# A causal-attention and spectral-mixing block: squares and centring change engine at the start, the last batch takes the order of the others

## The chip, the cores and the metric

One core of a Trainium2 chip runs the whole kernel. Five engines work side by side and meet only at semaphores: TensorE (PE), VectorE (DVE), ScalarE (ACT), GpSimd (POOL) and SyncE (SP), which issues the DMAs. The metric is the device time of one execution in microseconds (us): the median of 3 runs of the kernel before is 583.01, the lowest 581.13, the highest 584.76. The trace shown here is one more execution, which took 580.59; its span from the first to the last instruction is 578.9.

## The reference

Input: tokens x, 8 batches of 512 tokens with 128 features, fp32 throughout. The block is

```
x = x + layernorm(attention(layernorm(x)))
x = x + layernorm(spectral(layernorm(x)))
```

`attention`: an RMS norm with a weight; projections to 16 query heads, 8 key heads and 8 value heads of 64 features; every query and key vector divided by its own L2 norm and multiplied by a learned gain; scores of each pair of query heads with one key head, through `tanh(s/50)*50` and times 1/8; a causal mask; softmax; the product with the values; an output projection back to 128 features. `spectral`: FFT over the features, a product with a sparse complex matrix, the real part of the inverse FFT, plus a bias. That is linear, so the kernel folds it into one 128x128 matrix `mix` and one bias row.

## The kernel before, in words

**Tiling.** A batch is four tiles of 128 tokens. The eight key heads go in four pairs (`PAIRS`); a pair is two units (`UN` = 8 units in a batch), a unit being two key heads with one query head each. The transposed scores of a unit (keys in partitions, queries along the row) come in three pieces (u = 0, 1, 2) of two 512-column banks. Only blocks on or below the causal diagonal are computed: key tile j meets queries from j*128 on.

**One unit.** PE writes scores (L402); ACT takes the tanh into `prob` (L697) and then one exponential over all 2,560 columns (L703); POOL zeroes the upper triangles of the diagonal blocks with four selects (L821); PE multiplies with the values into `acc` (L420). There are 4 `prob` buffers, used by the units in turn.

**Denominators.** DVE adds the four key tiles of a unit's probabilities into `p_sum` with three adds (L1007, L1010, L1012, function `sums`). When both units of a pair are summed, PE adds over the partitions with `pick` (L441): 16 products of 128 columns, each into its own 32 columns of the array, two matmul instructions each in fp32, so 32. DVE takes the reciprocal (L1018, `invert`). SP stores it to memory (`store_den`, L250), waits for it, and spreads it over the partitions with four DMAs (`spread_den`, L261), two for each half g. DVE weighs the value products with it (`weigh`, L1037, two halves, then one add of the two, L1045). `acc` has one half for each g, so the value products of a pair, `values(b, k)`, wait for the weighing of the pair before (`og_done`).

**Norms.** For the L2 norms ACT squares the projections (L662), PE sums the squares of two pairs at once (`sum_squares`, L379), DVE bounds the sums from below (`floor_squares`, L954) and takes inverse square roots by twelve short steps (`inverse_norms`, L971 to L982). SP stores them (`store_norms`, L274) and spreads them to `scale` (`spread_norms`, L284); DVE multiplies keys and queries with them (`normalize`, L992, L994). Scores of a pair wait for its `normalize`.

**Order.** Each engine's queue is written out by hand, and an engine runs its queue strictly in order. A batch b is `iteration(b, ...)` on every engine, four pairs i each. In PE's queue a pair is: four score pieces with `beside` between the second and the third (the next batch's projections, the output projection of the batch before, the mixing of two batches before), the value products of the pair before (`values_of_pair`), the last two score pieces, the denominators of the pair before. So batch b's values and denominators run one pair late. In the last batch (b = 7, `prep` false, nothing left to project) the two are swapped: denominators ahead of the last two score pieces, value products behind them. There, DVE likewise has `invert` ahead of `normalize`. SP's queue of a batch begins with the reciprocal of the batch before's third pair, then stores the norms for pairs 2 and 3 (`store_norms(b, 1)`, waiting for DVE's twelve steps), waits for the spread to land, spreads the norms, loads tokens, and only then stores the reciprocal of the batch before's last pair (`store_den(p, 3)`).

**Two shared banks.** Everything but scores and value products goes through two PSUM banks in the fixed sequence of `bank_sequence`: a writer waits until the use two places earlier has been copied out.

**Start and end.** Ahead of the first batch, batch 0's projections run with all their copies on ACT. The squares of pairs 0 and 2 are DVE multiplies (L950), those of pairs 1 and 3 POOL multiplies (L853); batch 1's tokens are centred on POOL (L809, after the factors of L794). The squared sums of pairs 2 and 3 are formed on PE before the token transposes of batch 1 and so before the first scores. Behind the last batch come a tail of x1's transposes, the mixing, twelve transposes that only keep PE busy (`last_warm`), the value products of the last two units with the last denominators between them, the spread of the last reciprocal by matmul instead of DMA (`last_fan`, L514), the output projection in halves, and the last norms.

Of the kernel before, what the change touches and what calls it, by code (L numbers as in the profile page):

```python
# [46 lines left out]
def bank_sequence():  # L47
# [4 lines left out]
    uses += [("v", 0, t) for t in range(T)] + [("ssq", 0, 1), ("xT", 1)]  # L52
# [32 lines left out]
def build(nc, x, norm_w, wq, wkv, wout, q_gamma, k_gamma, w_real, w_imag, bias, dft, out):  # L85
# [3 lines left out]
    with ctx:  # L89
# [117 lines left out]
        def _(sp):  # L207
# [83 lines left out]
            def iteration(b, par, post, late, prep, ahead):  # L291
# [4 lines left out]
                store_norms(b, 1)  # L296
                if post:
                    spread_landed(p, 2)
                spread_norms(b, 2)
# [4 lines left out]
                if post:  # L304
                    store_den(p, 3)
                    spread_den(p, 3)
                    spread_landed(p, 3)
                spread_norms(b, 3)
# [33 lines left out]
        def _(pe):  # L342
# [83 lines left out]
            def denominators(b, i):  # L426


                q = UN * b + G * i
# [3 lines left out]
                for t in range(T):  # L433
                    for g in range(G):
                        for h in range(2):
# [3 lines left out]
                            else:  # L439
                                src = p_sum[(q + g) % S_BUFS][:, h, (t - 1) * P:t * P]  # L440
                            mm = pe.matmul(bank_of(*use)[rows, 0:P], pick[:, t, :], src, start=(t == 0),  # L441
                                           stop=(t == T - 1))
                mm.then_inc(written(*use)[0], 1)
# [96 lines left out]
            def beside(b, i, post, late, prep, ahead):  # L540


                p, nb = b - 1, b + 1
                if prep:
                    project(nb, i)
# [33 lines left out]
            def iteration(b, par, post, late, prep, ahead):  # L579
                p, nb = b - 1, b + 1  # L580
                for i in range(PAIRS):
# [5 lines left out]
                    if prep:  # L587
                        values_of_pair(b, i, post)
                    elif i >= 1:
                        denominators(b, i - 1)  # L590
                    else:
                        denominators(p, PAIRS - 1)
                    scores(b, i, 1, 1)
                    scores(b, i, 1, 2)
                    if not prep:
                        values_of_pair(b, i, post)
                    elif i >= 1:
# [22 lines left out]
            for i in range(2):  # L620
                pe.wait_ge(first_sq[i], 2)
            sum_squares(("ssq", 0, 1), (0, 1))
# [6 lines left out]
            denominators(B - 1, PAIRS - 1)  # L629
# [10 lines left out]
        def _(act):  # L640
# [107 lines left out]
            for i in range(PAIRS):  # L748
                p_copy(0, i, range(3))
            v_copy(0, range(T))  # L750
            token_copy(1)
            batches(iteration)
# [14 lines left out]
        def _(gp):  # L767
# [80 lines left out]
            def first_squares(i):  # L848
                for k in (1, 2):
                    wait(gp, *copied("pj", 0, i, k))  # L850
                if i == 3:
                    wait(gp, *written("ssq", 0, 0))
                gp.tensor_tensor(sq[1][:], raw[i][:], raw[i][:], ALU.mult).then_inc(first_sq[1], 1)  # L853

            rstd(0, 0, EPS_RMS_LN)
            first_squares(1)
            rstd(0, 1, EPS_RMS_LN)
            center_tokens(1)
            first_squares(3)
# [9 lines left out]
        def _(ve):  # L869
            def center_first():  # L870
                wait(ve, rs_done[0], 1)
# [157 lines left out]
            def weigh(b, i, groups=range(G)):  # L1029
# [8 lines left out]
                if G - 1 not in groups:  # L1038
                    return
# [201 lines left out]
```

## Time and profile before

| | |
|---|---|
| median of 3 runs (lowest, highest) | 583.01 us (581.13, 584.76) |
| the profiled execution, and its span | 580.59 us, 578.9 us |
| mean granted PE clock | 0.981 of full speed |
| busy: PE, DVE, ACT, POOL | 541.7, 438.5, 432.0, 198.6 us |
| share of the chain that ended last | PE 56%, DVE 18%, ACT 7%, issue 6%, DMA 3%, POOL 2% |
| adds of `sums`, mean of one: L1007, L1010, L1012 | 938, 704, 453 ns, 64 of each |
| selects L821, mean of one | 506 ns, 256 of them |
| square on ACT L662, mean of one | 1,494 ns, 28 of them |
| spread of a reciprocal, issue to landing | 3.2 us (median) |
| spread of norms, issue to landing | 5.1 us (median) |

How to read it: an engine is busy while one of its instructions runs, whether or not it is late; a busy PE is not PE at its peak. The chain is followed back from the last instruction to what released each step. The start of the kernel lies in the first 45 us, and the last batch begins with PE's scores at 490.47 us.

### The profile page before, as it was taken

What the parts mean: (1) busy time and instruction counts of PE and PEld (TensorE: products, weight loads), DVE (VectorE), ACT (ScalarE), POOL (GpSimd) and SP (SyncE); (2) the same over time, 40 slices, a digit from 0 to 9 for tenths busy, and PEclk for the clock granted to TensorE, in tenths of its full rate; (3) what the DMA queues carried; (4) which work ended last, traced back from release to release, by engine and by line L of the source; (5) the groups of instructions that cost most, each with busy time, mean ns of one, the idle gap of its engine ahead of it and who ended that gap; (6) DMA issues with size and microseconds to landing.
All of it is one profiled execution on the core that took longest, in us unless ns stands there. A gap on an engine that the chain in (4) does not pass through costs nothing.

```text
span 578.9 us, 12053 instructions
## 1 busy us (share of the span) xinstructions
PE 541.7 (94%) x4555; PEld 299.7 (52%) x4555; DVE 438.5 (76%) x1017; ACT 432.0 (75%) x448; POOL 198.6 (34%) x383
## 2 busy tenths in 40 slices
PE   6788999999999999999999999999999999949993
PEld 4343555456454655456455645455454655526462
DVE  4786657886786778768986778859885788839976
ACT  2359888887889788987888788986988877853820
POOL 2514422261422533343323524243222314321433
PEclk9899999999999999999999999999999999979997
DMA  5225133433435143533526233433425323143111
GB/s 168 57 67 129 46 97 96 117 97 81 96 102 133 46 96 105 116 92 96 115 78 151 47 91 92 116 95 97 102 61 134 78 75 105 37 118 96 65 55 37
DMA packets 36471, 53.28 MB, mean 92 GB/s; under 512 B 4277, under 2 KB 23998, under 8 KB 36414
## 3 DMA queue, kind: packets, MB, share of 16 engines
q1 hardware_dynamic: 36414, 52.52, 36.0%
q8 instruction: 36, 0.59, 0.4%
q14 instruction: 21, 0.17, 0.1%
HBM read 47.26 MB, written 5.24 MB: 91 GB/s over the span
## 4 chain that ended last, share of the span: by engine, by line
PE 56%; DVE 18%; ACT 7%; issue 6%; DMA 3%; POOL 2%; SPq 1%; POOLq 0%; DVEq 0%; ACTq 0%
PE acc L420 24%; PE score L402 13%; PE bank L363 5%; PE bank L451 4%; PE bank L441 4%; ACT prob L697 3%; PE bank L371 3%; ACT prob L703 2%; DVE p_sum L1007 2%; DVE ln L935 2%; DVE p_sum L1010 2%; DVE xres L1055 2%; DVE og L1037 2%; PE bank L379 1%; DVE ysq L978 1%
## 5 line engine op out<-in xcount | busy, mean ns | idle before, releaser
L821 POOL TENSOR_SCALAR_AFFINE_SELECT prob<-prob 128x256 f32<-128x256 f32 x256 | 121.1, 506 | 276.0 <-ACT prob L703 276.0
L697 ACT ACTIVATE prob<-score 128x768 f32<-128x768 f32 (+1 forms) x192 | 163.0, 882 | 62.6 <-PE score L402 61.7
L402 PE MATMUL score<-raw 64*128 64x512 f32 (+3 forms) x1024 | 166.0, 453 | 2.6 <-ACT prob L697 2.6
L420 PE MATMUL acc<-prob,vs 128*64 128x512 f32 (+3 forms) x1024 | 146.5, 439 | 8.6 <-DVE og L1037 8.1
L703 ACT ACTIVATE prob<-prob 128x2560 f32<-128x2560 f32 x64 | 150.0, 2344 | 1.0
L420 PEld LDWEIGHTS acc<-prob,vs 128*64 128x64 f32 x1024 | 68.8, 138 | 100.7 <-issue 63.9
L402 PEld LDWEIGHTS score<-raw 64*128 64x128 f32 x1024 | 86.6, 188 | 48.5 <-issue 32.0
L363 PE MATMUL bank<-xT,w_c 128*128 128x512 f32 x192 | 98.0, 632 | 4.7 <-DVE ssg L954 2.9
L1018 DVE RECIPROCAL rden<-bank 128x128 f32<-128x128 f32 x32 | 30.6, 956 | 63.6 <-PE bank L441 63.6
L652 ACT COPY raw<-bank 128x512 f32<-128x512 f32 x96 | 56.1, 585 | 23.7 <-PE bank L363 23.6
L1037 DVE TENSOR_TENSOR og<-acc,spread 128x512 f32<-128x512 f32 x64 | 42.3, 685 | 36.0 <-DMA spread<-den_rows 34.5
L1007 DVE TENSOR_TENSOR p_sum<-prob 128x768 f32<-128x768 f32 x64 | 60.0, 938 | 3.9 <-POOL prob L821 3.7
L363 PEld LDWEIGHTS bank<-xT,w_c 128*128 128x128 f32 x192 | 31.3, 189 | 60.8 <-issue 27.7
L994 DVE SCALAR_TENSOR_TENSOR raw<-raw,gain,scale 128x512 f32<-128x512 f32 x64 | 49.3, 811 | 0.0
L1010 DVE TENSOR_TENSOR p_sum<-p_sum,prob 128x512 f32<-128x512 f32 x64 | 45.1, 704 | 3.5 <-POOL prob L821 1.5
L662 ACT ACTIVATE sq<-raw 128x1536 f32<-128x1536 f32 x28 | 41.8, 1494 | 0.9 <-issue 0.4
L792 POOL TENSOR_SCALAR ln<-ln 128x4 f32<-128x4 f32 x29 | 7.5, 257 | 80.7 <-DVE ln L938 80.6
L371 PE MATMUL bank<-w_c,xT 128*128 128x512 f32 x64 | 32.5, 626 | 0.0
L794 POOL TENSOR_TENSOR ln<-ln,minus_half 128x4 f32<-128x4 f32 x29 | 30.7, 1059 | 2.4
L1012 DVE TENSOR_TENSOR p_sum<-p_sum,prob 128x256 f32<-128x256 f32 x64 | 29.0, 453 | 2.2
L451 PEld LDWEIGHTS bank<-w_out,late 128*128 128x128 f32 x224 | 25.5, 192 | 4.0 <-issue 4.0
L441 PE MATMUL bank<-p_sum,pick 128*32 128x128 f32 x768 | 27.5, 277 | 0.0
(115 smaller groups left out, 468.2 us busy)
## 6 DMA issues: line engine op xcount, KB each, us to landing
scale<-rn_rows SPq DMA_DIRECT2D x64, 384.0 KB, 5.1
spread<-den_rows SPq DMA_DIRECT2D x124, 128.0 KB, 3.2
xin<-in_L_attn_tokens_dram SPq DMA_DIRECT2D x8, 256.0 KB, 5.5
xres<-in_L_attn_tokens_dram SPq DMA_DIRECT2D x8, 256.0 KB, 5.4
den_rows<-rden SPq DMA_DIRECT2D x31, 64.0 KB, 1.5
out_dram<-res SPq DMA_DIRECT2D x7, 256.0 KB, 5.3
rn_rows<-rn SPq DMA_DIRECT2D x17, 64.0 KB
prob<-in_L_attn_Wkv_dram SPq DMA_DIRECT2D x2, 256.0 KB, 3.9
```

Of the source, the lines that this page charges most:

```text
L363: pe.matmul(bank_of(*use)[:], w_c[:, (3 * i + k) * P:(3 * i + k + 1) * P], xT[:], start=True, stop=True).then_inc(written(*use)[0], 1)
L371: pe.matmul(bank_of("v", m, t)[:], xT[:, t * P:(t + 1) * P], w_c[:, QK:], start=True, stop=True)\
L402: mm = pe.matmul(s[:, h, at:at + N - j * P], kq[rows, 0, j * P:(j + 1) * P], kq[rows, 1 + g, j * P:N], start=True, stop=True)
L420: mm = pe.matmul(acc[h * DH:(h + 1) * DH, g, j * P:N], vs[j][b % V_BUFS][:, head * DH:(head + 1) * DH], prob[q % P_BUFS][:, P_AT[j][h]:P_A ...
L441: mm = pe.matmul(bank_of(*use)[rows, 0:P], pick[:, t, :], src, start=(t == 0), stop=(t == T - 1))
L652: act.copy(raw[n % RAW_BUFS][:, k, :], bank_of("pj", m, i, k)[:]).then_inc(copied("pj", m, i, k)[0], 1)
L697: act.activation(prob[q % P_BUFS][:, at:at + 2 * w].rearrange("p (g n) -> p g n", g=2), score[(UNITS * k + u) % 2][:, :, 0:w], ACT.Tanh).t ...
L703: act.activation(prob[q % P_BUFS][:], prob[q % P_BUFS][:], ACT.Exp, scale=SOFTCLAMP * DH ** -0.5)\
L821: gp.affine_select(out=blk, in_=blk, compare_op=ALU.is_ge, fill=0.0, base=0, pattern=[[0, 2], [1, P]], channel_multiplier=-1).then_inc(mas ...
L1007: ve.tensor_tensor(s[:], first, second, ALU.add).then_inc(sum_done, 1)
L1010: ve.tensor_tensor(s[:, :, P:], s[:, :, P:], rest[:, :, 0:2 * P], ALU.add).then_inc(sum_done, 1)
L1037: ve.tensor_tensor(og[g][:], acc[:, g, :], spread[:, g, :], ALU.mult).then_inc(og_done, 1)
```

## The change

Start: the squares of pairs 1 and 3 move from POOL to ACT, between ACT's copies (pair 1's behind the copies of pair 1, pair 3's behind the copy of batch 1's transposed tokens). The centring of batch 1 moves from POOL to DVE, behind `floor_squares("ssq", 0, 0)`. The squared sums of pairs 2 and 3 move in PE's queue from before batch 1's token transposes to behind the second score piece of the first pair, and the bank sequence follows.

Last batch: PE has the order of the other batches. Its denominators no longer use `p_sum`: `last_denominators` adds all ten key and query blocks of a unit's head straight from `prob`, 40 products of 128 columns (80 matmul instructions) instead of 16 (32). DVE's `sums` of the batch are gone (those of the batch before's last unit stay), and `invert` stands behind `normalize` as in the other batches. SP stores the norms for pairs 2 and 3 behind the store and spread of the batch before's last reciprocal.

The diff, cut to its core:

```diff
 def bank_sequence():
-    uses += [("v", 0, t) for t in range(T)] + [("ssq", 0, 1), ("xT", 1)]
+    uses += [("v", 0, t) for t in range(T)] + [("xT", 1), ("ssq", 0, 1)]
 # SP, iteration
                 if post:
                     store_den(p, 2)
                     spread_den(p, 2)
-                store_norms(b, 1)
-                if post:
-                    spread_landed(p, 2)
-                spread_norms(b, 2)
+                if prep:
+                    store_norms(b, 1)
+                    if post:
+                        spread_landed(p, 2)
+                    spread_norms(b, 2)
                 if post:
                     load_residual(p)
...
                     store_den(p, 3)
                     spread_den(p, 3)
                     spread_landed(p, 3)
+                if not prep:
+                    store_norms(b, 1)
+                    spread_norms(b, 2)
                 spread_norms(b, 3)
                 store_den(b, 0)
 # PE
             def denominators(b, i):
+                if b == B - 1:
+                    return last_denominators(i)
...
+            def last_denominators(i):
+                q = UN * (B - 1) + G * i
+                use = ("den", B - 1, i)
+                wait(pe, mask_done, 4 * (q + G))
+                wait(pe, *vacant(*use))
+                for t in range(T):
+                    for j in range(t + 1):
+                        for g in range(G):
+                            for h in range(2):
+                                at = P_AT[j][h] + (t - j) * P
+                                rows = slice((2 * h + g) * TILE_C, (2 * h + g + 1) * TILE_C)
+                                mm = pe.matmul(bank_of(*use)[rows, 0:P], pick[:, t, :],
+                                               prob[(q + g) % P_BUFS][:, at:at + P], start=(t == 0), stop=(t == j == T - 1))
+                mm.then_inc(written(*use)[0], 1)
 # PE, beside
+                if b == 0 and i == 0:
+                    for k in range(2):
+                        pe.wait_ge(first_sq[k], 2)
+                    sum_squares(("ssq", 0, 1), (0, 1))
                 if prep:
                     project(nb, i)
 # PE, iteration
                     scores(b, i, 1, 0)
-                    if prep:
-                        values_of_pair(b, i, post)
-                    elif i >= 1:
-                        denominators(b, i - 1)
-                    else:
-                        denominators(p, PAIRS - 1)
+                    values_of_pair(b, i, post)
                     scores(b, i, 1, 1)
                     scores(b, i, 1, 2)
-                    if not prep:
-                        values_of_pair(b, i, post)
-                    elif i >= 1:
+                    if i >= 1:
                         denominators(b, i - 1)
                     elif post:
                         denominators(p, PAIRS - 1)
 # PE, start and tail
             project_values(0, range(T))
-            for i in range(2):
-                pe.wait_ge(first_sq[i], 2)
-            sum_squares(("ssq", 0, 1), (0, 1))
             token_transpose(1)
             batches(iteration)
...
             values(B - 1, UN - 2)
-            denominators(B - 1, PAIRS - 1)
+            last_denominators(PAIRS - 1)
             values(B - 1, UN - 1)
 # ACT, start (first_squares: the same waits as POOL's had, then ACT.Square)
-            for i in range(PAIRS):
-                p_copy(0, i, range(3))
+            p_copy(0, 0, range(3))
+            p_copy(0, 1, range(3))
+            first_squares(1)
+            p_copy(0, 2, range(3))
+            p_copy(0, 3, range(3))
             v_copy(0, range(T))
             token_copy(1)
+            first_squares(3)
             batches(iteration)
 # POOL, start
             rstd(0, 0, EPS_RMS_LN)
-            first_squares(1)
             rstd(0, 1, EPS_RMS_LN)
-            center_tokens(1)
-            first_squares(3)
             batches(iteration)
 # DVE, iteration
                     if i >= 1:
-                        sums(b, G * i - 1)
+                        if prep:
+                            sums(b, G * i - 1)
                     elif post:
                         sums(p, UN - 1)
                     if not prep:
...
                             weigh(p, i + 2)
-                        if i >= 1:
-                            invert(b, i - 1)
-                        else:
-                            invert(p, PAIRS - 1)
                         if i == 3:
                             first_residual(p)
                             x1_stats(p)
...
                         normalize(b, i + 1)
                     elif prep:
                         normalize(nb, 0)
-                    if prep:
-                        if i >= 1:
-                            invert(b, i - 1)
-                        elif post:
-                            invert(p, PAIRS - 1)
+                    if i >= 1:
+                        invert(b, i - 1)
+                    elif post:
+                        invert(p, PAIRS - 1)
                     if i == 0 and not prep:
                         inverse_norms(2 * b + 2, "ssq", b, 1)
-                    sums(b, G * i)
+                    if prep:
+                        sums(b, G * i)
 # DVE, start and tail
             floor_squares("ssq", 0, 0)
+            center_first(1)
             inverse_norms(1, "ssq", 0, 0)
...
-            weigh(B - 1, PAIRS - 2, (0,))
-            sums(B - 1, UN - 1)
-            weigh(B - 1, PAIRS - 2, (1,))
+            weigh(B - 1, PAIRS - 2)
             invert(B - 1, PAIRS - 1)
```

## Rows read from the trace of the kernel before

**Rows 1.** Timeline, DVE and POOL at the start: start us, us, engine, line, operation, out<-in

```profile
6.46 1.11 DVE L873 TENSOR_SCALAR xin<-xin,ln,ln 128x128 f32<-128x128 f32 x4 [1.42 <-POOL ln L794]
...
16.60 2.26 DVE L971 TENSOR_SCALAR ssh<-ssg 128x128 f32<-128x128 f32 x1
...
24.88 0.23 DVE L971 TENSOR_SCALAR ssh<-ssg 128x128 f32<-128x128 f32 x1 [1.07 <-DMA rn_rows<-rn]
...
25.12 3.33 POOL L809 TENSOR_SCALAR xin<-xin,ln,ln 128x128 f32<-128x128 f32 x4
...
27.49 0.29 DVE L982 SCALAR_TENSOR_TENSOR rn<-yxx,rn 128x128 f32<-128x128 f32 x1
...
28.42 2.75 POOL L853 TENSOR_TENSOR sq<-raw 128x1536 f32<-128x1536 f32 x1
...
28.60 2.72 DVE L982 SCALAR_TENSOR_TENSOR rn<-yxx,rn 128x128 f32<-128x128 f32 x1
...
33.63 1.41 DVE L994 SCALAR_TENSOR_TENSOR raw<-raw,gain,scale 128x512 f32<-128x512 f32 x2
```

**Rows 2.** Timeline, PE at the start; in brackets the idle time before, and its releaser

```profile
23.86 3.18 PE L363 MATMUL bank<-xT,w_c 128*128 128x512 f32 x4 [2.94 <-DVE ssg L954]
...
33.16 1.52 PE L379 MATMUL bank<-sq,mark 128*32 128x128 f32 x48 [2.10 <-DVE sq L950]
...
35.20 1.77 PE L402 MATMUL score<-raw 64*128 64x512 f32 x8
```

**Rows 3.** Chain of waits in the last batch: start us, us, what

```profile
499.35 0.94 DVE rden L1018
...
506.29 2.45 DMA rn_rows<-rn
...
510.73 4.91 DMA den_rows<-rden
...
515.66 0.45 SPq L261
...
519.24 0.70 DVE og L1037
...
519.99 5.93 PE acc L420 x32
...
561.24 1.98 PE score L514 x16
```

**Rows 4.** Timeline, PE in the last batch, columns as in rows 1

```profile
510.55 0.66 PE L441 MATMUL bank<-prob,pick 128*32 128x128 f32 x8 [3.66 <-DVE p_sum L1012]
...
527.55 3.84 PE L451 MATMUL bank<-w_out,late 128*128 128x128 f32 x32
...
555.55 2.38 PE L420 MATMUL acc<-prob,vs 128*64 128x512 f32 x16
```

**Rows 5.** Timeline, PE, DVE and SP: one round of denominators

```profile
533.04 0.43 PE L441 MATMUL bank<-prob,pick 128*32 128x128 f32 x8
...
534.05 1.57 PE L402 MATMUL score<-raw 64*128 64x384 f32 x12
...
534.19 0.96 DVE L1018 RECIPROCAL rden<-bank 128x128 f32<-128x128 f32 x1 [0.68 <-PE bank L441]
...
535.17 0.33 SPq L250 DMA_DIRECT2D den_rows<-rden  x1
...
535.55 4.53 PE L420 MATMUL acc<-prob,vs 128*64 128x512 f32 x32
...
536.72 2.36 SPq L261 DMA_DIRECT2D spread<-den_rows  x4
```

**Rows 6.** Windows: stretch, length, busy by engine, PEclk (granted clock), DMA share, GB/s

```profile
24.00:28.00 4.00, 4.00 (x6) 1.62 (x7) 2.81 (x10) 1.17 (x2) 3.89 (x5) 0.57 0.53 136
```

**Rows 7.** Timeline, DVE: first weighing of the last batch

```profile
496.21 0.69 DVE L1037 TENSOR_TENSOR og<-acc,spread 128x512 f32<-128x512 f32 x1 [0.93 <-DMA spread<-den_rows]
```

**Rows 8.** Tile scale, SP, 508.5 to 510.2 us: DMA issue to landing

```profile
DMA to landing us min/median/max: 4.0/4.7/5.5
```

More of the change, by code:

```diff
@@ L747, in _, with first_squares @@
             token_copy(0)
-            for i in range(PAIRS):
-                p_copy(0, i, range(3))
+            def first_squares(i):
+                for k in (1, 2):
+                    wait(act, *copied("pj", 0, i, k))
+                if i == 3:
+                    wait(act, *written("ssq", 0, 0))
+                act.activation(sq[1][:], raw[i][:], ACT.Square).then_inc(first_sq[1], 1)
+            p_copy(0, 0, range(3))
[3 more added lines that the diff above has]
+            p_copy(0, 3, range(3))
             v_copy(0, range(T))
             token_copy(1)
+            first_squares(3)
             batches(iteration)
@@ L846, in iteration @@
                         rstd(1, p, EPS_LN)
[L848 to L853, printed above, removed]
             rstd(0, 0, EPS_RMS_LN)
-            first_squares(1)
             rstd(0, 1, EPS_RMS_LN)
-            center_tokens(1)
-            first_squares(3)
             batches(iteration)
@@ L869, in _, with center_first @@
         def _(ve):
-            def center_first():
-                wait(ve, rs_done[0], 1)
+            def center_first(m):
+                wait(ve, rs_done[0], m + 1)
                 for t in range(T):
-                    ve.tensor_scalar(xin[0][:, t, :], xin[0][:, t, :], ln[0][1][:, t, 0:1], ln[0][3][:, t:t + 1],
+                    ve.tensor_scalar(xin[m][:, t, :], xin[m][:, t, :], ln[0][1][:, t, 0:1], ln[0][3][:, t:t + 1],
                                      ALU.subtract, ALU.mult).then_inc(x_centered, 1)
@@ L1027, in setup_fan, with weigh @@
                       .then_inc(fan_done, 1)
-            def weigh(b, i, groups=range(G)):
+            def weigh(b, i):
                 n = PAIRS * b + i
@@ L1033, in weigh @@
                 wait(ve, o_done, n)
-                for g in groups:
+                for g in range(G):
                     wait(ve, av_done, G * n + g + 1)
@@ L1037, in weigh @@
                     ve.tensor_tensor(og[g][:], acc[:, g, :], spread[:, g, :], ALU.mult).then_inc(og_done, 1)
-                if G - 1 not in groups:
-                    return
                 wait(ve, og_done, G * (n + 1))
@@ L1173, in _ @@
             token_stats(0)
-            center_first()
+            center_first(0)
             setup_weights()
```

## The prediction

> **What bounds the kernel now.** I read the page first (busy shares, then the chain that ended last), then the start and the last batch in the timeline, then the chain of waits of the last 100 µs, then the granted clock in short windows. PE is busy 94% of the span and carries most of the chain: the middle seven batches are one PE queue, and nothing in the diff touches what they wait for. The change can only act at the two ends.
>
> At the start PE waits for DVE. The reader should see two DVE instructions of normal size that last 2.26 and 2.72 µs. The second begins 0.18 µs after a POOL multiply of 2.75 µs and ends with it [rows 1]; the same step of the round before takes 0.29 µs at 27.49, and L971 takes 0.23 µs at 24.88, when POOL is not multiplying [rows 1]. So both squares on POOL stop the chain of inverse norms that the first scores wait for [rows 1, 2].
>
> In the last batch the chain of waits leaves PE. A reciprocal made at 499.35 is stored only at 510.73, because SP's queue stands behind the norm store of 506.29 and its landing; that store lands 4.91 µs later in traffic, the weighing starts at 519.24, and only then may the value products of pair 0 overwrite the accumulator [rows 3]. PE idles 3.66 µs before the denominators [rows 4] and stands again before 519.99, where 32 products take 5.93 µs for 4.53 elsewhere [rows 3, 5]. The price of an idle stretch beyond its own length is the clock: after 2.94 µs of idling [rows 2] the mean granted clock of the next 4 µs is 0.57, that is mostly the 1.2 GHz level instead of 2.4 [rows 6].
>
> **The change, part by part.**
>
> *Start.* Squares of pairs 1 and 3 go from POOL to ACT, centring of batch 1 from POOL to DVE, and the squared sums of pairs 2 and 3 from before the first scores to behind the second.
> - Chain 0 of the inverse norms loses 2.26 − 0.23 = 2.03. On ACT the first square sits between copies that wait for PE anyway; I take 0.1 for it, and its cover is that wait.
> - Chain 1 began at 24.88, waiting for the norm store; that becomes 22.85. The centring could begin at 25.12 [rows 1], now 23.09, and four centrings on DVE took 1.11 (6.46) [rows 1]; DVE stands until POOL has the factors, and chain 1, queued behind, begins at 24.2, 0.7 earlier.
> - Chain 1 then loses 2.72 − 0.29 = 2.43. The first key and query are normalized at 33.63 + 0.70 = 34.33 before, now at 31.2.
> - Scores then start at 31.25 instead of 35.20. The squared sums, 33.16 to 34.61 (the transposes behind them), are 1.45 before the projections now. Net **−2.5**. Bounds: −3.1 (DVE's own gain), and −1.1 if the clock falls in the wait of some 3 µs that PE now has ahead of these scores (one fall costs 5.93 − 4.53 = 1.4). The second square on ACT lies in that wait. If it grew past it, the squared sums would be late next.
>
> *Last batch, freed queue.* SP does the store and spread of the previous batch's last reciprocal ahead of the norms. *Last batch, new order.* PE does value products before the last two scores and denominators at the end of the pair. DVE's 7 sums of the batch and the one in the tail go, about 2.1 µs each; DVE idles around them, so I cost that at nothing: the cover is the wait for spreads. The sums of batch 6's last unit stay.
>
> The new order makes a ring: value products, two scores, denominators, reciprocal, store, spread, weighing, next value products. Before, the denominators stood ahead of a pair's value products, and a spread had 14 µs until it was wanted. The ring: products 4.5 (they start at 535.55), scores 1.5, denominators to reciprocal 1.15, reciprocal to store 0.98, store to spread 1.55 [rows 5], spread to weighing 3.58, weighing to products 0.75 [rows 3]: **14.0** µs. The denominators now come straight from the probabilities: 80 matmul instructions in place of 32. The 32 take 1.01 (533.04 to 534.05) [rows 5], 31.6 ns each, so 48 more are 1.5; bounds 1.3 and 1.7. Such a ring is **15.5**.
>
> The Trainium skill (TensorE: Matmul & The Clock Gate, "Back-to-back issue gap") gives about 55.8 ns between lone 128-column matmuls on the fast clock; by it the 48 would be an estimated 2.7, and the end some 5 µs later still. The row is the nearer case: products over all 128 columns of the array take 3.84 for 32 [rows 4], 120 ns each, and four 32-column groups in turn a quarter of that.
>
> Step by step:
> 1. Pair 0, first products: the spread lands and the weighing starts at 496.21 [rows 7] as before; products at 496.96. The denominators of batch 6 follow them, in the old form.
> 2. Next products at 496.96 + 14.0 = **511.0** (before: 519.99). Here the freed queue pays.
> 3. The norms of pairs 2 and 3 now wait on SP for the landed spread: about 511.75 for the store (the chain behind it on DVE now waits for the reciprocal, 504.1 to 505.0, and ends near 508.9, so it is hidden by this landing), +2.58 to the spread of the scales (2.45 [rows 3] and 0.13 of SP's own steps), 0.55 to its second transfer, up to 5.5 to land [rows 8]: 520.4. DVE normalizes key and query in 1.35: scores at 521.7, though PE is free at 519.5. Normalizing ends at 522.4, and only then does DVE come to the reciprocal, which queues behind it: products at 522.4 + 0.98 + 1.55 + 3.58 + 0.75 = **529.3**. PE would be there at 529.0 (scores 3.5, output projection 3.8 [rows 4]), so that is hidden. Without this wait the ring gives 526.5; price 2.8, bounds 0 and 5 (transfers of the third pair beside it).
> 4. Pair 3: 529.3 + 15.5 = **544.8**. PE has only scores to cover the 7 µs.
> 5. Tail: 544.8 + 15.5 = **560.3** (before: 555.55). Transposes and mixing, some 3.7 µs up to 555.55 [rows 4], cover half of the round.
> 6. Half products 2.25, denominators 2.5, half products 2.25: the spreading by matmul starts at **567.3**, before 561.24 [rows 3]. Behind it everything waits as before.
>
> End **+6.1**, start −2.5: **+3.6** on the fast clock. To that come falls of the clock. The new idle stretches of PE are about 2.3 (before 496.96), 2.5 (511.0), 2.2 (521.7), 2.8 (544.8) and 3.3 (560.3). A fall after 2.94 and one after 3.66 are on record [rows 2, 4], none after the 2.10 ahead of 33.16 [rows 2]: so the last is likely, the one before it even, the others less. I take one to two falls, 2.1.
>
> The sum is +5.7. Against the profiled execution (580.6, its span 578.9 and 1.7 around it) that is 586.3; the median of the runs shown is 583.0, 2.4 above it, and I forecast on the median: **588.7**.
>
> **The rivals.**
> - *Clock and scales.* A fall in four stretches (5.6) and the scales 2.2 late: 583.0 + 3.6 + 7.8 = 594.4. For it: each stretch lies near the two on record, and the two scale spreads go out together. Against: 2.10 µs did no harm, and a scale spread landed in 4.0 to 5.5 [rows 8].
> - *Covered rounds, faster.* The place is PE's wait ahead of each pair's value products. The 9 µs that the freed queue wins at 511.0 stay won if every later round is covered by scores and by the work beside them. PE alone would go through the batch in 504.0 + 13.0 + 15.8 + 12.0 + 10.7 = 555.5 (end of the old denominators; then scores 3.5, 8.5 for products, scores and denominators, and mixing 1.0, projection 3.8, nothing; tail 3.7 + 7.0) at the point where it stood at 561.24: −5.7, with the start −8.2, **574.8**. It decides for this side if denominators to weighed accumulator takes under 4 µs; the rows say 7. Only the round beside the output projection has as much.
> - *Dear denominators.* If the new products overlap two deep and not four, 60 ns each [rows 4], 48 cost 2.9, four rounds 5.6 more: 594.3. Against: the same `pick`, the same groups in the same turn. The page named above points this way.
> - *No falls, scales in time.* 3.6 − 2.8 = +0.8: **583.8**, to 585.5 with part of the scale wait. For it: ACT and DVE are emptier, and the norm store may find its spread landed sooner.
>
> **How the numbers follow.** About 1% is what a measurement of this kernel can tell from no change; that is 5.8 µs, so 577.2 and 588.8. Forecast (586 to 591) 0.55, about half of it beyond 588.8; clock and scales 0.17; dear denominators 0.03; no falls 0.18; covered rounds 0.07. Faster by over 1%: 0.07. Within: 0.27 + 0.18 = 0.45. Slower: 0.28 + 0.17 + 0.03 = 0.48. The range leaves out the covered rounds and the far end of the two slowest cases: 582.5 (third rival with a start of −3.1 and less in DVE's wait) to 593.5.
>
> **What would show it.** Right: no DVE step near 2.7 µs at the start; first scores near 31, projections of batch 1 some 2.5 earlier; in the last batch a store of the reciprocal at once after it, PE waiting for the weighing on DVE (L1037 before) four times, for some 2 to 3.5 µs; scores of pair 2 waiting for DVE's normalizing; 320 matmul instructions of the new denominators at about 31 ns. Wrong: PE without idle stretches ahead of the value products in the last batch (covered rounds); the first scores after 33 (a new wait on ACT or DVE at the start); a denominator stretch of over 3 µs; the norm store of the last batch before the spread.

## The result, and the profile after

The changed kernel takes **592.34 us** (591.19 to 593.33, four runs) beside 582.24 for the kernel before: 1.0147 of it, 95% interval 1.0109 to 1.0186. Runs of before lie in two groups, near 580.8 and near 584.5, so a difference of medians can be off by a few microseconds where few runs were made; I give the ratio with each. Forecast were 588.7, and 582.5 to 593.5 as the range. The time lies in the range and on the forecast side; one term of the sum was too small, as shown below.

The profiled execution took 592.15, its span is 590.3: 11.4 more than the one before. The last batch's first scores start at 490.59, before at 490.47. The spread by matmul starts at 572.44 in the chain of waits, before at 561.24 [rows 3]. Nearly all of the loss, 11.1 us, lies between these two points. Here is PE's timeline of the changed kernel there (start us, us, engine, line, operation, out<-in, count; in brackets the idle time before and its releaser):

```profile
490.59 1.77 PE L406 MATMUL score<-raw 64*128 64x512 f32 x8
...
497.31 4.53 PE L424 MATMUL acc<-prob,vs 128*64 128x512 f32 x32 [2.49 <-DVE og L1055]
...
511.28 4.53 PE L424 MATMUL acc<-prob,vs 128*64 128x512 f32 x32 [1.78 <-DVE og L1055]
...
517.24 2.39 PE L464 MATMUL bank<-prob,pick 128*32 128x128 f32 x80
522.46 2.37 PE L406 MATMUL score<-raw 64*128 64x512 f32 x8 [2.83 <-DVE raw L1012]
524.76 4.85 PE L474 MATMUL bank<-w_out,late 128*128 128x128 f32 x32
...
531.26 4.53 PE L424 MATMUL acc<-prob,vs 128*64 128x512 f32 x32
...
546.50 6.22 PE L424 MATMUL acc<-prob,vs 128*64 128x512 f32 x32 [2.73 <-DVE og L1055]
...
563.81 3.94 PE L424 MATMUL acc<-prob,vs 128*64 128x512 f32 x16 [3.33 <-DVE og L1055]
```

The reader should see the ring: four times PE stands until DVE has weighed the accumulator, once until DVE has normalized pair 2. After three of the five waits the work behind is longer than its like elsewhere: 2.37 for 1.77 and 4.85 for 3.84, 6.22 for 4.53, 3.94 for 2.37, together 4.9. That is the clock. The window view (stretch, length, busy by engine, granted clock PEclk, DMA share, GB/s) says so:

```profile
522.00:526.00 4.00, 3.54 (x14) 2.00 (x15) 3.93 (x12) 1.83 (x2) 1.48 (x2) 0.69 0.29 65
546.00:550.00 4.00, 3.50 (x18) 1.77 (x20) 3.19 (x7) 1.12 (x1) 1.93 (x4) 0.68 0.29 88
563.00:567.00 4.00, 3.19 (x12) 1.32 (x14) 2.08 (x3) 0.00 (x0) 0.00 (x0) 0.68 0.37 101
```

The waits of PE in the last batch, summed (what waited, for whom, us in total, times, longest):

```profile
PE acc L424 <- DVE og L1055: 10.3, 4, 3.3
PE score L406 <- DVE raw L1012: 2.8, 1, 2.8
```

And the chain of waits shows what lies behind one of them (start us, us, what):

```profile
537.29 2.37 PE bank L464 x80
539.68 0.97 DVE rden L1036
540.66 1.51 DMA den_rows<-rden
542.19 0.45 SPq L261
...
542.69 2.95 DMA spread<-den_rows
...
545.75 0.70 DVE og L1055
...
546.50 6.22 PE acc L424 x32
```

Denominators, reciprocal, store, spread, weighing, next products: nothing else runs on PE from 543.8 to 546.5. The freed queue is there too: the reciprocal ready at 505.39 is stored at 505.40, where before the same one, ready at 500.29 (499.35 and 0.94), was stored at 510.73 [rows 3].

At the start DVE's two long steps of 2.26 and 2.72 us [rows 1] are gone (DVE of the changed kernel):

```profile
16.91 0.23 DVE L989 TENSOR_SCALAR ssh<-ssg 128x128 f32<-128x128 f32 x1
...
23.33 1.11 DVE L891 TENSOR_SCALAR xin<-xin,ln,ln 128x128 f32<-128x128 f32 x4 [1.24 <-POOL ln L822]
...
27.75 0.29 DVE L1000 SCALAR_TENSOR_TENSOR rn<-yxx,rn 128x128 f32<-128x128 f32 x1
```

and PE's first scores begin at 31.15 instead of 35.20 [rows 2], but two pieces of work behind them were on the slow clock, and a third at 45.97:

```profile
31.15 2.58 PE L406 MATMUL score<-raw 64*128 64x512 f32 x8 [2.82 <-DVE raw L1012]
33.66 2.34 PE L383 MATMUL bank<-sq,mark 128*32 128x128 f32 x48
...
45.97 3.29 PE L406 MATMUL score<-raw 64*128 64x512 f32 x8 [2.09 <-ACT prob L714]
```

In this pair of traces the start wins nothing by the first value products (55.80, before 55.94). Whether that holds was the first thing to try.

### The profile page after: what moved, and what is told of

It is laid out like the page before. It is cut to its first block, busy times and chain, and to the rows that moved or that the text cites. A ratio compares the mean times of both kernels' runs of the same rounds, so it can differ in the third digit from the quotient of the medians.

```text
span 590.3 us, 12404 instructions
## 1 busy us (share of the span) xinstructions
PE 550.7 (93%) x4747; PEld 307.0 (52%) x4747; DVE 420.0 (71%) x997; ACT 434.8 (74%) x450; POOL 190.4 (32%) x377
## 4 chain that ended last, share of the span: by engine, by line
PE 58%; DVE 17%; DMA 6%; issue 5%; ACT 5%; POOL 1%; SPq 1%; POOLq 0%; DVEq 0%
PE acc L424 24%; PE score L406 14%; PE bank L367 5%; PE bank L474 4%; PE bank L447 4%; DMA spread<-den_rows 3%; ACT prob L714 3%; PE bank L375 2%; DVE p_sum L1025 2%; DVE og L1055 2%; DVE xres L1071 2%; DVE ln L953 2%; DMA den_rows<-rden 2%; ACT prob L720 2%; DVE p_sum L1028 2%
## 5 line engine op out<-in xcount | busy, mean ns | idle before, releaser
L849 POOL TENSOR_SCALAR_AFFINE_SELECT prob<-prob 128x256 f32<-128x256 f32 x256 | 123.4, 515 | 292.4 <-ACT prob L720 292.4
L424 PE MATMUL acc<-prob,vs 128*64 128x512 f32 (+3 forms) x1024 | 148.4, 443 | 14.4 <-DVE og L1055 14.0
L367 PE MATMUL bank<-xT,w_c 128*128 128x512 f32 x192 | 96.7, 626 | 2.0 <-DVE ssg L972 0.9
L1025 DVE TENSOR_TENSOR p_sum<-prob 128x768 f32<-128x768 f32 x56 | 52.1, 930 | 2.9 <-POOL prob L849 2.8
L1028 DVE TENSOR_TENSOR p_sum<-p_sum,prob 128x512 f32<-128x512 f32 x56 | 39.3, 702 | 2.6 <-POOL prob L849 0.7
L820 POOL TENSOR_SCALAR ln<-ln 128x4 f32<-128x4 f32 x29 | 6.2, 215 | 93.4 <-DVE ln L956 93.3
L1010 DVE TENSOR_TENSOR raw<-raw,scale 128x512 f32<-128x512 f32 x32 | 22.2, 694 | 7.4 <-DMA scale<-rn_rows 7.4
L474 PE MATMUL bank<-w_out,late 128*128 128x128 f32 x224 | 27.3, 282 | 0.0
```

What stands on the lines that cost most here:

```text
L367: pe.matmul(bank_of(*use)[:], w_c[:, (3 * i + k) * P:(3 * i + k + 1) * P], xT[:], start=True, stop=True).then_inc(written(*use)[0], 1)
L424: mm = pe.matmul(acc[h * DH:(h + 1) * DH, g, j * P:N], vs[j][b % V_BUFS][:, head * DH:(head + 1) * DH], prob[q % P_BUFS][:, P_AT[j][h]:P_A ...
L474: mm = pe.matmul(bank_of("op", p)[:, t * P:(t + 1) * P], oT[:, c, t * P:(t + 1) * P], w_out[:, c, :], start=(c == 0), stop=(c == 3))
L849: gp.affine_select(out=blk, in_=blk, compare_op=ALU.is_ge, fill=0.0, base=0, pattern=[[0, 2], [1, P]], channel_multiplier=-1).then_inc(mas ...
L1025: ve.tensor_tensor(s[:], first, second, ALU.add).then_inc(sum_done, 1)
L1028: ve.tensor_tensor(s[:, :, P:], s[:, :, P:], rest[:, :, 0:2 * P], ALU.add).then_inc(sum_done, 1)
```

## Experiments

Three theories stood after the result. **Ring**: the new order puts the round trip of the denominators between two value products, so the order is the loss. **Denominators**: the direct sums on PE cost it. **Falls**: the lower clock behind the waits costs most of it, at both ends.

**The two ends apart.** `e1_start` has only the start part (squares to ACT, centring to DVE, squared sums moved), `e2_end` only the rest:

```diff
 # e1_start, on the kernel before
 # ACT
+            first_squares(1)
...
+            first_squares(3)
 # POOL
-            first_squares(1)
...
-            center_tokens(1)
-            first_squares(3)
 # DVE
+            center_first(1)
 # PE: sum_squares(("ssq", 0, 1), (0, 1)) behind the second score piece
 # e2_end, on the kernel before: the SP, PE and DVE edits of the last batch
```

> Only the start of the change (squares on ACT, centring on DVE, squared sums behind the second score); the last batch as before. Clock theory: DVE's 2.5 us are won, first scores near 31.2 instead of 35.2, but PE's wait ahead of them lets the clock fall, and by the value products near 56 us at most 1 us is left: 0 to -1 against before. Theory that the gain holds: -2.5. Theory that the start itself loses: +2 or more.

Measured: 579.33 (578.68 to 581.27, ten runs), ratio 0.9943 [0.9919, 0.9966]: 3.3 us faster (2.0 to 4.7). Its trace has the same slow pieces as the changed kernel (2.40, 2.52, 3.36 us). So the gain of the start holds although the clock takes part of it, and what I had read from one pair of traces fell: the execution traced before took 580.59, where the median of its runs beside `e1_start` is 584.43.

> Only the part of the last batch (freed queue, new order, denominators straight from the probabilities); the start as before. Ring theory: all of the loss is here, +10 to +11 against before, with PE waiting for the weighing four times. Theory that the start carries part of the loss: +7 or less.

Measured: 596.0 (593.26 to 597.78), ratio 1.0227 [1.0167, 1.0287]: +13 us. First scores of the last batch to the spread by matmul take 493.60 to 575.58, 82.0 us, as in the changed kernel (81.8; before 70.8). All of the loss is at this end.

**Which part of the end.** `e4_old_order` is the changed kernel with the old order of the last batch in PE's and DVE's queues, `e5_sums` the changed kernel with the old denominators and DVE's sums:

```diff
 # e4_old_order, PE
-                    values_of_pair(b, i, post)
+                    if prep:
+                        values_of_pair(b, i, post)
+                    elif i >= 1:
+                        denominators(b, i - 1)
...
 # e5_sums, PE
-                if b == B - 1:
-                    return last_denominators(i)
```

> The changed kernel with the order of the last batch put back: denominators ahead of the last two scores, value products behind, reciprocal ahead of normalize; the longer denominators from the probabilities, the freed queue and the new start stay. Ring theory: the spread of a pair has the next pair's scores and value products to hide behind; the tail's spread by matmul starts near 556 instead of 572, about -5 against before and -15 against the changed kernel. Theory that the longer denominators carry the loss (4 x 1.4 and what they delay): +6 or more against before, the order being worth nothing.

Measured: 577.63 (574.46 to 579.33), ratio 0.9896 [0.9863, 0.9929]. With nothing but the order turned back the kernel is 14.6 us faster than the changed one (1.0147 − 0.9896 of some 583), and faster than before. PE's timeline of it:

```profile
511.14 4.53 PE L424 MATMUL acc<-prob,vs 128*64 128x512 f32 x32
519.29 2.09 PE L406 MATMUL score<-raw 64*128 64x512 f32 x8 [3.63 <-DVE raw L1019]
521.31 5.12 PE L474 MATMUL bank<-w_out,late 128*128 128x128 f32 x32
...
531.90 4.53 PE L424 MATMUL acc<-prob,vs 128*64 128x512 f32 x32
...
544.34 4.53 PE L424 MATMUL acc<-prob,vs 128*64 128x512 f32 x32
...
552.53 2.38 PE L424 MATMUL acc<-prob,vs 128*64 128x512 f32 x16
```

No value product waits, and those at 544.34 follow those at 531.90 after 12.4 us instead of 15.2. What is left is one wait for the normalizing of pair 2, and the slow clock behind it.

> The changed kernel with the old denominators (DVE's sums, 32 matmul instructions) in the last batch; new order, freed queue and new start stay. Ring theory: each round is 14.0 instead of 15.5 and the tail's denominators are 1.4 shorter, so -4 to -5 against the changed kernel, still +5 to +6 against before, and PE's waits ahead of the value products as long as before. Theory that the longer denominators carry the loss: level with before or faster.

Measured: 588.69 (587.34 to 589.74), ratio 1.0102 [1.0059, 1.0145]; 2.6 us less than the changed kernel by the ratios, 3.7 by the medians, with intervals that overlap. The waits for the weighing are all there. The direct denominators are a small part of the loss, or none.

```profile
PE acc L424 <- DVE og L1036: 12.8, 5, 4.8
```

I had expected 4 to 5 us less than the changed kernel, with rounds of 14.0. Its round from 532.45 to 547.53 is 15.08, beside 15.24 in the changed kernel. DVE's timeline shows why: with the old denominators its sums are back, and they stand ahead of the weighing, which begins only when the last of them has ended. The chain of waits goes through the sums ahead of three weighings.

```profile
546.45 0.42 DVE L1011 TENSOR_TENSOR p_sum<-p_sum,prob 128x256 f32<-128x256 f32 x1
546.79 0.68 DVE L1036 TENSOR_TENSOR og<-acc,spread 128x512 f32<-128x512 f32 x1
```

So in this round the direct denominators cost PE about what they save on DVE. In the last round, from 547.53 to 562.98, no sums stand ahead of the weighing; less its fall (6.02 for 4.53) it is the 14.0 expected.

**Which half of the order.** `e9_den_first` is the changed kernel with denominators and reciprocal ahead of the value products, but the products still ahead of the last two score pieces:

```diff
 # PE, last batch
+                    denominators(...)
                     values_of_pair(b, i, post)
                     scores(b, i, 1, 1)
                     scores(b, i, 1, 2)
-                    denominators(...)
 # DVE, last batch: invert ahead of normalize
```

> The changed kernel with half of the old order back in the last batch: the denominators (and VectorE's reciprocal) stand ahead of the value products, both ahead of the last two score pieces. If the loss is the round trip of the denominators that now starts behind the products (theory of the ring: 15.2 us a round against 11.8): close to the changed kernel with the whole old order, 576 to 582. Rival (it is the place of the products relative to the scores, which makes ScalarE late): 587 or more.

Measured: 582.86 (580.12 to 585.3, ten runs), ratio 0.9996 [0.9969, 1.0023], between the two. So the ring theory holds for the larger part: the place of the denominators, with their reciprocal, is worth 8.8 us (1.0147 − 0.9996), and the rival has its share: the products ahead of the scores cost 5.8 more (0.9996 − 0.9896), each give or take some 3 by the intervals. The waits of PE in its last batch say how:

```profile
PE score L406 <- ACT prob L720: 3.8, 4, 2.1
PE bank L489 <- ACT x1T L709: 3.2, 1, 3.2
...
PE acc L424 <- DVE og L1061: 0.5, 1, 0.5
```

The wait for the weighing is gone, and PE waits for ACT instead: the last two score pieces of a pair come to ACT only behind the 4.53 us of products; ACT stands 4.3 us before them, four times, and is late behind them. Part of the 5.8 is the clock again: behind the wait of 3.2 three pieces take 3.0 us longer (in `e4_old_order` 1.6 behind its one wait). In the changed kernel ACT stands before these scores too (4.56, 3.85, 1.99, 6.49), but PE waits for it only 1.9 us in all: there the longer wait hides it.

**The freed queue alone.** `e3_queue` is the kernel before with SP's part only, `e7_start_queue` with the start as well:

```diff
 # SP
+                if prep:
                     store_norms(b, 1)
...
+                if not prep:
+                    store_norms(b, 1)
+                    spread_norms(b, 2)
                 spread_norms(b, 3)
```

> The kernel before with one edit: in the last batch the rows of the accumulators leave for memory as soon as they are normalized, so that SyncE's queue no longer holds later stores behind them; order of PE and VectorE, denominators and start stay the old ones. If the queue was what held the value products of pair 0 and the norm wait (theory of the freed queue): about 6 us faster than before, last_fan near 555 instead of 561, the scores of pair 2 near 520 instead of 526. Rival (the freed queue is worth little, the direct denominators are what made the old order fast): 2 us or less.

The edit is the one of the diff and not the one that this text describes: no rows of the accumulators leave earlier; the store of the norms goes behind the store and spread of the reciprocal. Measured: 576.73 (575.61 to 578.65), ratio 0.9915 [0.9885, 0.9946]: 5 us faster. In PE's timeline the products that began at 519.99 [rows 3] are at 515.77 and do not wait, and the spread by matmul begins 5 us earlier:

```profile
511.05 0.66 PE L445 MATMUL bank<-prob,pick 128*32 128x128 f32 x8 [3.65 <-DVE p_sum L1016]
...
512.91 2.93 PE L406 MATMUL score<-raw 64*128 64x384 f32 x12
515.77 5.16 PE L424 MATMUL acc<-prob,vs 128*64 128x512 f32 x32
520.86 1.77 PE L406 MATMUL score<-raw 64*128 64x512 f32 x8
...
556.18 2.05 PE L518 MATMUL score<-rden,fan 128*128 128x128 f32 x16
```

> The kernel before with two parts of the change: the new start (centring off GpSimd) and the freed queue of SyncE in the last batch; old order and old denominators. If the two add up: about 9 us faster than before, near 575, and faster than the changed kernel with the old order (577.6), whose direct denominators it lacks. Rival (direct denominators are needed for the gain of the queue): 579, as the start alone.

Measured: 573.84 (573.32 to 576.01), ratio 0.9876 [0.9841, 0.991]: 7.2 us faster, a little under the sum of its parts (3.3 and 5.0). Against `e4_old_order`, which differs from it by the direct denominators alone, the intervals overlap: what these cost or give in the old order stays open, within some 4 us.

**The clock's share.** `e6_fill` is the changed kernel with transposes put into PE's waits; nothing they write is read. `e10_changed` and `e11_fill` are the changed kernel and the same fill once more, on one chip:

```diff
+            def keep(n, *use):
+                wait(pe, *vacant(*use))
+                for _ in range(n):
+                    pe.transpose(bank_of(*use)[:, 0:P], ident[:], ident[:])
...
+                    if not prep:
+                        keep(14, "den", b if i else p, i - 1 if i else PAIRS - 1)
                     values_of_pair(b, i, post)
 # the same ahead of pair 2's first scores; LAST_WARM 12 -> 28
```

> The changed kernel with 14 transposes of 128 columns into a bank that is free, ahead of each wait of value products in the last batch and ahead of the scores of pair 2, and 28 instead of 12 behind the end; nothing they write is read. They lie inside PE's waits. If the lower clock behind these waits is a price of its own (falls theory): the products and scores behind the waits go back to their full-clock lengths (4.85 to 3.84, 6.22 to 4.53, 3.94 to 2.3) and the time is about 5 us below the changed kernel, near 587. Rival (the waits themselves are the whole loss): 592, no change. If they delay the work instead: slower than 592.

Measured: 587.91 (586.79 to 590.15), ratio 1.0116 [1.0077, 1.0154]. The lengths behind the waits are those of the fast clock (3.84 for the output projection, 4.53, 2.38), yet the stretch from the first scores to the spread by matmul is only 1.4 us shorter (489.32 to 569.68). The spread ahead of the fourth products took 4.22 us in this trace and 2.95 in the changed kernel's (chain above), which takes back 1.3. So it was tried again beside the changed kernel.

> The changed kernel as it is, run again beside the next one on the same chip, to measure the share of the clock in the loss: 592 by its earlier runs.

> The changed kernel with transposes inside PE's waits of the last batch, again, on the same chip as the changed kernel. If the lower clock behind the waits is worth its 5 us of longer instructions: 5 us below the changed kernel. If most of it lies beside the denominators' round trip (start to fan of the last batch was only 1.4 us shorter): 1.5 to 2.5 us below.

Measured on one chip: 592.11 (589.11 to 593.61, ratio 1.016 [1.0124, 1.0196]) without and 589.06 (587.03 to 591.38, ratio 1.0109 [1.0072, 1.0146]) with the fill. The fill gives 3.0 us, between the two expected prices (5, and 1.5 to 2.5), though the two intervals overlap. As the 14 transposes ahead of the products in pair 2 lie in no wait (these products follow at once), they cost some of what the rest wins; by the medians the falls cost 3 or more, and how much more is not shown. Nor does the fill always hold the clock: in the trace of `e11_fill` the scores of pair 2 are slow behind what is left of their wait, 2.82 for 1.77.

```profile
522.12 2.82 PE L406 MATMUL score<-raw 64*128 64x512 f32 x8 [1.87 <-DVE raw L1021]
```

The fill leaves the changed kernel slower than before: the waits are the larger part.

The profiled run of `e10_changed` (589.11, the fastest of its six) tells more than the medians. Its PE timeline at the places shown above:

```profile
32.41 1.77 PE L406 MATMUL score<-raw 64*128 64x512 f32 x8 [2.82 <-DVE raw L1012]
34.11 1.52 PE L383 MATMUL bank<-sq,mark 128*32 128x128 f32 x48
...
45.60 1.77 PE L406 MATMUL score<-raw 64*128 64x512 f32 x8 [2.09 <-ACT prob L714]
...
489.53 1.77 PE L406 MATMUL score<-raw 64*128 64x512 f32 x8
...
520.96 1.77 PE L406 MATMUL score<-raw 64*128 64x512 f32 x8 [2.83 <-DVE raw L1012]
...
543.89 7.52 PE L424 MATMUL acc<-prob,vs 128*64 128x512 f32 x32 [2.78 <-DVE og L1055]
...
562.16 2.37 PE L424 MATMUL acc<-prob,vs 128*64 128x512 f32 x16 [2.99 <-DVE og L1055]
...
569.10 2.05 PE L537 MATMUL score<-rden,fan 128*128 128x128 f32 x16
```

The same kernel, these waits the same to 0.4 us, and one fall in place of five: the products at 543.89, which take 7.52 for 4.53. Over the six runs the time goes roughly with the mean granted clock: 589.11 at 0.986, 590.98 at 0.983, 593.61 at 0.975, but 592.65 at 0.982.

**A version that beats both.** `e8_start_queue_fill` is `e7_start_queue` with 16 transposes ahead of the first scores, `e12_fill_norm` that with 14 more ahead of the denominators of the last batch's first pair:

```diff
 # PE
             token_transpose(1)
+            warm(16)
             batches(iteration)
 # e12_fill_norm, PE, last batch
+                        if i == 1:
+                            keep(14, "den", b, i - 1)
                         denominators(b, i - 1)
```

> As the start and the freed queue together, with 16 transposes of 128 columns more ahead of the first scores, inside PE's wait for the normalized keys; nothing they write is read. If the clock fall behind that wait costs: scores of pair 0 back from 2.4 to 1.8 us and squared sums from 2.5 to 1.5, together 1.5 to 3 us faster than without them. Rival (the next wait of DVE takes the time back): no change.

Measured: 572.57 (571.4 to 572.59), ratio 0.984 [0.9804, 0.9876]; on the same chip 1.3 us less than `e7_start_queue`, whose four runs all lie above its own. In its trace the first scores wait 1.08 instead of 2.82 and take 1.77, the squared sums 1.52; but these two lengths were the same in the profiled run of `e7_start_queue`, where the clock had not fallen. The two profiled runs also differ by 1.3 us, and their traces put it elsewhere. The last batch's first scores start at 488.56 in `e7_start_queue` and at 488.67 here. From there to the spread by matmul it is 65.5 us and 63.9, and the difference lies at the wait for the sums of pair 0 (4.16 and 3.66) and the slow products behind it, which this edit does not touch. That the transposes at the start win anything, because the clock falls there in fewer runs, is argued only.

> The new start, the freed queue, 16 transposes ahead of the first scores and, new, 14 transposes ahead of the denominators of the last batch's first pair, inside PE's wait of 3.66 us for the sums; old order, old denominators; nothing that the transposes write is read. If the clock fall behind that wait costs (scores of 128 keys 2.93 instead of 1.57, sums 0.2 more): 1.5 us below the same kernel without the 14 (572.6 against a before of 581.4), ratio near 0.982. Rival (the time is taken back at the wait for the scales): ratio 0.984, no change.

Measured: **571.0** (570.62 to 571.66), ratio 0.9796 [0.9759, 0.9834], the fastest version here. The intervals of the two overlap, but the trace shows the edit at work: the wait of 3.66 in `e8_start_queue_fill` is 1.59 behind the transposes, and the scores after it take 1.57 where they took 2.93. From the first scores to the spread by matmul it is 62.1 us instead of 63.9.

```profile
505.86 1.75 PE L508 MATMUL bank<-ident 128*128 128x128 f32 x14
509.20 0.43 PE L445 MATMUL bank<-prob,pick 128*32 128x128 f32 x8 [1.59 <-DVE p_sum L1026]
...
510.21 1.57 PE L406 MATMUL score<-raw 64*128 64x384 f32 x12
511.71 4.53 PE L424 MATMUL acc<-prob,vs 128*64 128x512 f32 x32
```

## Why the prediction came out as it did

Times since the last batch's first scores (490.47 before, 490.59 in the first trace of the changed kernel, 489.53 in the second):

| step | predicted | first trace | second trace |
|---|---|---|---|
| 1. first products | 6.5 | 6.7 | 6.1 |
| 2. second products | 20.5 | 20.7 | 20.3 |
| 3. scores of pair 2 | 31.2 | 31.9 | 31.4 |
| 3. third products | 38.8 | 40.7 | 39.1 |
| 4. fourth products | 54.3 | 55.9 | 54.4 |
| 5. tail | 69.8 | 73.2 | 72.6 |
| 6. spread by matmul | 76.8 | 81.8 | 79.6 |

- **The ring** was right, with its size. A round was predicted at 15.5 us; 531.26 to 546.50 is 15.24. The second trace follows the predicted times within 0.4 us up to the fourth products, where its one fall puts 2.99 on them; 79.6 less 3.0 is 76.6. The first trace less its 4.9 of falls is 76.9. So the +6.1 stands for the last batch without new falls.
- **The term that was mis-sized is the clock's.** I took "one to two falls, 2.1" for the last batch, and had a fall at the start only in a bound. The first trace lost 4.9 at the end and another 3.15 at the start (2.58 for 1.77, 2.34 for 1.52, 3.29 for 1.77), the second 3.0 at the end and none at the start. With 4.9 in place of 2.1 the sum is 591.5. A fall was priced at 1.4 from one row of before and can be 3.0. A dearer one stood in that same trace, behind the wait of 3.66 [rows 4]: 0.66, 1.51 and 2.93 for 0.43, 0.84 and 1.57 (`e3_queue` shows the same lengths), 2.3 together. I named the last wait as likely to fall, the one before it even and the others less; the scores of pair 2 fell in one trace of two. The rival of clock and scales had the falls of the end nearly right (5.6), and its 594.4 is nearer to 592.3 than my 588.7.
- **The scales** were its other half, and that half missed: the norm store went out at 511.97 (predicted 511.75), pair 2's scores came 0.2 to 0.7 later than predicted, not 2.2.
- **The start** was right in its steps (first scores at 31.15, predicted 31.25; at 32.41 in the second trace, where the launch was slower), and its −2.5 lies inside what `e1_start` measured (−2.0 to −4.7). My bound of −1.1 for a fall in the new wait was the right thing to fear: it fell in the first trace, and in the second not.
- **The direct denominators**: 80 instructions take 2.39 us, 29.9 ns each; I took 31.6, and 1.5 for the 48 more. The page of the Trainium skill that I weighed against it (TensorE: Matmul & The Clock Gate, "Back-to-back issue gap") gave 55.8 for each; the row decides against it for products in four column groups in turn. `e5_sums` puts the whole part at 2.6 to 3.7 us, less than four times my 1.5, because the old denominators bring DVE's sums back into the ring: 1.1 us in the round shown there (15.08 for 14.0). The sums, which I cost at nothing, would not be free in the new order.
- **Covered rounds** fell: four waits for the weighing, 10.3 us together. **Dear denominators** fell with the 29.9 ns. **No falls** was near no run of the changed kernel; even its fastest (589.1) had one.
- What I had as one step, "the new order", is two: `e9_den_first` shows 8.8 us for the denominators behind the products and 5.8 for the products ahead of the scores. I had only the first in mind; the second is hidden in the changed kernel and comes out when the first is mended.
- Not priced in the prediction: that the freed queue by itself was a gain of 5 us. I had the queue's 9 us at pair 0's products in a rival, but did not ask what it would be worth in the old order.

What was not tried: the squares on ACT and the centring on DVE apart, so no run shows which of the two freed DVE, only that both long steps went with both; the rows point at the squares, beside which the long step stood [rows 1].

## What to carry to other kernels

An order that is right in the middle of a kernel, where the next batch's work covers a round trip through memory, can be wrong in its last iteration: there the producer of the round trip has to stand as far ahead of its consumer as the queue allows. A change made of several parts is worth taking apart even when it loses, for here two of its parts (the start and the freed queue) win 7 us and the new order loses 14. Where PE must wait, transposes into a free bank that fit into the wait can keep its clock: in `e6_fill` and `e12_fill_norm` the work behind ran at its fast length, in `e11_fill` not behind every wait.

## What the hardware showed that I had not expected

- **The same wait ends on either clock.** After 2.82 us of idling ahead of the first scores the changed kernel ran them in 2.58 us in one run and in 1.77 in another, after 2.83 ahead of pair 2's scores in 2.37 and in 1.77, after 2.09 in 3.29 and in 1.77. The two levels are 1.2 and 2.4 GHz; the granted clock is 0.68 and 0.69 in the windows of the first trace shown above, and 0.50 from 544 to 548 us of the second. The falls priced above cost from 1.4 to 3.0 us. One trace of this kernel, with its waits of 2 to 3 us, is thus no measure of its clock.
- **Already the launch differs.** The 20 transposes that warm PE up took 3.80 us in the trace before, 4.11 in the first and 4.53 in the second of the changed kernel; a pair of traces is 0.3 to 0.7 us apart before any of the change has run. The Trainium skill (TensorE: Matmul & The Clock Gate, "Part 1: The HAM clock gate") says that the number of slow products at the start of one and the same kernel differs from run to run; 4.11 and 4.53 us for the same 20 transposes of the changed kernel agree.
- **Not every POOL instruction stops DVE.** The two-operand multiplies of 2.75 us did [rows 1], but beside the four centrings on POOL (3.33 us from 25.12) DVE's step at 27.49 took its usual 0.29 [rows 1]. The Trainium skill (SBUF — State Buffer, "SBUF: two separate sides") says that a VectorE operation with two SBUF inputs and a GpSimd operation that reads SBUF share a port pair, that whichever starts first holds it for its whole instruction, and that the other blocks. The step of 2.72 beside a multiply agrees. The step at 27.49 has two such inputs as well, and beside the centrings it was not held up.
